# Moving the last small-operation block ("steer") of a row-tile pair ahead of the first mix's output copies on ScalarE

**Profiler page.** How to read it: one execution, slowest core, us unless ns; L and a number is a source line. 1 busy time by engine, 2 the same in 40 slices (tenths; PEclk the granted TensorE clock), 3 DMA queues, 4 the chain that set the end, 5 groups by cost and what they waited for, 6 DMA issues and landing times.

```text
span 1047.6 us, 12795 instructions
## 1 busy us (share of the span) xinstructions
PE 969.1 (93%) x3847; PEld 647.1 (62%) x3847; DVE 891.6 (85%) x2800; ACT 665.8 (64%) x1447; POOL 148.8 (14%) x139
## 2 busy tenths in 40 slices
PE   4899999898899999898989999889989997999997
PEld 3777786587667665575756654346455655646566
DVE  4799997498988999998989107999999999999997
ACT  4555796373677887787862325837695777768302
POOL 0000000111011203123032000320210221020311
PEclk9799999999999999999999999999998999999999
DMA  9503320334102011010100003211110020111102
GB/s 297 198 5 157 161 81 0 121 124 158 41 3 79 1 41 41 1 41 1 41 4 38 1 1 125 81 40 41 41 41 21 21 81 0 41 41 41 40 1 81
DMA packets 14872, 62.14 MB, mean 59 GB/s; under 512 B 2000, under 2 KB 8400, under 8 KB 8400
## 3 DMA queue, kind: packets, MB, share of 16 engines
q1 hardware_dynamic: 14800, 61.30, 16.0%
HBM read 57.10 MB, written 4.19 MB: 59 GB/s over the span
## 4 chain that ended last, share of the span: by engine, by line
DVE 42%; PE 39%; ACT 12%; issue 5%; DMA 1%; DVEq 0%; POOL 0%; SPq 0%; ACTq 0%; POOLq 0%
PE banks L990 23%; DVE mbuf L1360 8%; PE banks L1106 6%; DVE arena L1446 6%; DVE mbuf L1440 4%; DVE nmax L1332 4%; DVE arena L1558 3%; DVE arena L1230 3%; PE banks L980 3%; ACT lifted L756 2%; DVE arena L1234 2%; PE banks L1025 2%; ACT arena L581 2%; PE banks L1011 2%; DVE junk L1367 2%
## 5 line engine op out<-in xcount | busy, mean ns | idle before, releaser
L990 PE MATMUL banks<-arena 128*128 128x256 f32 (+1 forms) x1024 | 351.2, 493 | 5.0 <-issue 2.6
L990 PEld LDWEIGHTS banks<-arena 128*128 128x128 f32 x1024 | 189.8, 192 | 121.5 <-issue 106.7
L990 PE MATMUL banks<-Xn,arena 128*128 128x257 f32 (+1 forms) x1024 | 239.3, 382 | 0.7 <-ACT arena L581 0.7
L990 PEld LDWEIGHTS banks<-Xn,arena 128*128 128x128 f32 x1024 | 188.3, 191 | 35.1 <-issue 10.9
L581 ACT ACTIVATE arena<-banks 128x512 f32<-128x512 f32 (+3 forms) x206 | 103.6, 524 | 132.3 <-PE banks L1011 82.3
L566 POOL TENSOR_TENSOR Xb<-Xb,arena 128x256 f32<-128x256 f32 x94 | 108.5, 1154 | 549.4 <-ACT arena L581 459.0
L1360 DVE SCALAR_TENSOR_TENSOR mbuf<-arena,th 128x2048 uint8<-128x2048 f32 x56 | 134.1, 2432 | 0.9
L1332 DVE TENSOR_REDUCE nmax<-banks 128x1 f32<-128x2048 f32 x32 | 72.9, 2278 | 67.5 <-PE banks L1025 67.5
L1042 PE MATMUL banks<-arena 128*128 128x257 f32 x512 | 117.0, 389 | 7.6 <-DVE arena L1234 7.6
L1446 DVE MAX8 arena<-mbuf 128x8 f32<-128x64 f32 (+1 forms) x768 | 120.7, 233 | 2.2
L1042 PEld LDWEIGHTS banks<-arena 128*128 128x128 f32 x512 | 98.1, 194 | 26.2 <-DVE arena L1234 11.5
(11 more groups left out here) (181 smaller groups left out, 1035.3 us busy)
## 6 DMA issues: line engine op xcount, KB each, us to landing
arena<-in_adj SPq DMA_DIRECT2D x48, 1024.0 KB, 4.8
Xb<-in_x SPq DMA_DIRECT2D x4, 512.0 KB, 7.3
x_scratch<-Xb SPq DMA_DIRECT2D x1, 2048.0 KB, 6.9
Xn<-x_scratch SPq DMA_DIRECT2D x1, 2048.0 KB, 10.8
out<-Xb SPq DMA_DIRECT2D x2, 896.0 KB, 4.2
U12s<-in_L_gnn_U SPq DMA_DIRECT2D x4, 256.0 KB, 9.2
U3s<-in_L_gnn_U SPq DMA_DIRECT2D x2, 256.0 KB, 8.8
arena<-in_L_gnn_W SPq DMA_DIRECT2D x1, 256.0 KB, 4.8
```

What stands on the lines that cost most here:

```text
L990: last = nc.tensor.matmul(pr[:, n % 2, 0:width], panel[:, j * P:(j + 1) * P], right[:, j, 0:width], start=j == 0, stop=j == NT - 1)
```

**Timings so far.**

- median of 3 runs: 1050.02 us (1049.52 to 1051.36)
- profiled execution: 1049.4 us, span 1047.6 us
- TensorE (PE) busy: 969.1 us, 93%
- VectorE (DVE) busy: 891.6 us, 85%
- ScalarE (ACT) busy: 665.8 us, 64%
- chain that ended last: DVE 42%, PE 39%, ACT 12%, issue 5%

**Reference program.**

```python
def _adj_from_feats(Xa, W1, W2, W3):
    Q = Xa @ W1
    K = Xa @ W3
    logits = Q @ W2 @ K.T / TAU
    idx = jnp.argsort(-logits, axis=1)
    vals = jnp.take_along_axis(logits, idx, axis=1)
    csum = jnp.cumsum(jax.nn.softmax(vals, axis=1), axis=1)
    k_i = jnp.sum(csum < P_NUC, axis=1) + 1
    ...
    masked = jnp.where(keep, logits, -jnp.inf)
    return jax.nn.softmax(masked, axis=1)
...
h = jnp.maximum(_layernorm(x, axis=-1), 0.0)
x = x + _L0_gnn_ref(h, adj, ...)
h = jnp.maximum(_layernorm(x, axis=-1), 0.0)
# X = h, S = adj + eye, Rf = S / row sums, Rb = S / row-scaled column sums
for s in range(STEPS):                       # STEPS = 2
    A = _adj_from_feats(Xa, W1, W2, W3)
    Xf = Rf @ Xf
    Xb = Rb @ Xb
    Xa = A @ Xa
    Z = Z + (Xf @ U1[s] + Xb @ U2[s] + Xa @ U3[s])
# layernorm(X + Z) * gamma + beta, added to x
```

**Patch.** In step one, the last steer of the pair is no longer taken ahead of the odd tile's use_mix, but ahead of the even tile's use_mix. It so passes the copies of use_mix a (two) and of the second use_spread (four). No operation is added or left out. This holds for five pairs (the steers of pairs 3 to 7, counted from 0); the earlier steers stay where they were.

```diff
-LIFTS_BEFORE = ({"spread": 1, "mix": 1, "odd_mix": 1, "turn_mix": 1, "odd_use_mix": 1}, {"mix": 1, "odd_mix": 2, "second": 3})
+LIFTS_BEFORE = ({"spread": 1, "mix": 1, "odd_mix": 1, "turn_mix": 1}, {"mix": 1, "odd_mix": 2, "second": 3})
...
                     tasks.append(lifts.pop(0))
                 if lifts:
                     tasks.append(lifts.pop(0))
+        if kind == "use_mix" and t % 2 == 0 and lifts and lifts[0][0] == "steer":
+            tasks.append(lifts.pop(0))
         if kind == "flip" and t % 2 == 0:
             tasks += lifts
             lifts = []
```

**After the run.** About level: a run takes 0.33% less time than it did.

| | before | after |
|---|---|---|
| median of 16 runs | 1050.18 us | 1047.3 us (1044.79 to 1050.04) |
| ratio after / before | | 0.9967, 95% interval 0.9956 to 0.9979 |
| span of the profiled execution | 1047.6 us | 1044.3 us |
| mean granted TensorE clock | 0.976 | 0.979 |

The change is faster by 0.33%, 0.21% to 0.44%; that is 2.2 to 4.6 us of 1050.

A forecast was written before the change was run, and what follows sets the result against it. VectorE and TensorE, neither full, were taken as tied in a loop; three of four steer waits (6.8 - 2.8 = 4.0 us) are saved, 1050.0 - 4.0 = 1046.0 us. With small terms the forecast was 1045.9 us, range 1043.6 to 1048.4.

The forecast's parts named there:

- the steer fits into ScalarE's idle time: Middle pairs of step one: the 2.4 us steer fits almost whole into 2.63 us of idle ScalarE, ending near 443.1 us.
- the copies held back cost little: Use_mix a's copies wait behind the steer; TensorE's second PSUM slot comes up to 2.4 us late; at worst 1051 us.
- three waits count and the fourth does not: VectorE's waits for the last steer: the first three save 4.0 us, the fourth, 2.8 us, nothing, as TensorE sets the pace.
- The period of 43.45 us: Middle pairs of step one: without the 1.35 us wait, VectorE's own work limits the period, about 43.45 us instead of 44.83.
- The clock, named as a small term: Shorter TensorE stalls may raise its granted clock above 0.96 and give up to 2 us more.

**Why the prediction was right, and which term was off.**

**The cause.** VectorE began the threshold search of the next pair only once ScalarE's last steer (a dozen tiny operations that move the threshold) had signalled, and that steer stood behind six copies that waited for TensorE. Taken ahead of them, it runs in ScalarE's idle time, and VectorE begins at once. With the steer moved but its signal alone held back, the time was that of the kernel before (ratio 0.9994, 0.9967 to 1.0022), and the stage, the stretch of pairs that the change acts on, took 224.94 us in the profile, against 224.45 us before and 220.37 us after the change. So the gain of 0.33% comes from VectorE's earlier begin, and the new order of the copies alone shows none.

**That the steer fits into ScalarE's idle time: right.** The forecast put its end at 443.1 us, from 2.4 us of steer in an idle time of 2.63 us. It ended at 443.15 us, and the even use_mix was copied from 443.15 us instead of 443.29 us. VectorE's wait in this pair (1.35 us) became zero.

**That the copies held back cost little: right.** The forecast named it as the strongest way to the other side, up to 1.0 us more where TensorE is the limit. In the last pair TensorE waited 0.20 us for the copies behind the moved steer. With all steers moved but the last, its block there took 6.95 us, and with the last moved as well 7.41 us, both at the full clock: a cost of 0.46 us.

**That three waits count and the fourth does not: right.** With all steers moved but the last the ratio was 0.9955 (0.9924 to 0.9987), and the stage took 219.85 us, no more than with all moved. With only the last steer moved the ratio was 0.9992 (0.9971 to 1.0013). In the last pair TensorE is busy in every microsecond, 44.04 of 44.04 us, so an earlier begin of VectorE is only slack there: from the start of that pair's spread (TensorE's products with the adjacency matrix) to the end of the span it took 509.8 us before, with a wait of 2.80 us, and 509.4 us after, with none.

**The period of 43.45 us: too short by 0.3 us.** Three times 1.35 us were to be saved, 4.0 us. The period became 43.74 us, and three pairs gave 3.29 us. The forecast took VectorE's other work as fixed. But its first probe went from 2.35 to 2.70 us, because it now begins while GpSimd still adds (8.47 us of adds from 443.96 us on), while the second probe stayed at 2.8 us. With these adds cut to 8 of 256 columns both probes took 2.35 us and the period was 42.45 us. This also confirms that VectorE's own work sets the period now. By the Trainium skill, "SBUF — State Buffer", section "SBUF: two separate sides", a VectorE operation with two SBUF inputs and a GpSimd operation that reads SBUF exclude each other for a whole instruction. The trace agrees: each probe reads two SBUF inputs. In the kernel before, an add that started 0.47 us into a probe took 2.46 us instead of 0.73, that probe kept its 2.35 us, and the next one took 2.81 us. After the change, where the adds were running already when the first probe began, both probes were longer, 2.70 and 2.80 us.

**The clock, named as a small term: its gain in the profile is luck as far as the runs tell.** In the last block of use matmuls, where TensorE sets the pace, 527.47 to 534.88 us took 7.41 us, before 529.40 to 537.79 us took 8.39 us. TensorE's clock in it was 1.00 instead of 0.83. That gave about 1.0 us back. The forecast expected a higher clock from shorter stalls of TensorE, and TensorE was indeed idle for 1.28 us ahead of this block instead of 2.85 us. But it was so because the clock had fallen one block earlier, behind 1.94 us of idle: there four matmuls took 3.35 us instead of 1.98 us, at a time when TensorE had to wait for ScalarE anyway. With all steers moved but the last, the last block stood behind 2.85 us of idle and ran at the full clock; with only the last one moved, it stood behind 2.85 us too and took 9.99 us:

```profile
522.41 3.35 PE L1108 MATMUL banks<-U12s,arena 128*128 128x512 f32 x4 [1.94 <-ACT arena L583]
527.47 1.96 PE L1108 MATMUL banks<-U3s,XT 128*128 128x512 f32 x4 [1.28 <-ACT arena L583]
...
530.06 3.75 PE L1109 MATMUL banks<-U3s,XT 128*128 128x512 f32 x4 [2.85 <-ACT arena L584]
```

The 1.0 us made up for 0.35 us of slower probe in the same pair and for most of the 0.7 us missing in the three pairs. So the stage shrank by 4.08 us, close to the 4.0 us of the forecast, by two errors of opposite sign.

**The total.** The measured gain, 0.9967 (0.9956 to 0.9979), is 3.5 us of 1050, with 2.2 to 4.6; the difference of the medians is 2.9 us, to 1047.3 us. The forecast was 1045.9 us, in a range of 1043.6 to 1048.4 us, a gain of 4.1 us, so somewhat too large. In the profiled execution the span fell by 3.3 us: 1.17 us were lost before the changed part with the same instructions there, 4.08 us were gained in it, and the rest moved by 0.4 us.

**What stays open.** How late the unmoved steer is depends on TensorE's clock. With only the last steer moved, two unmoved steers behind blocks at full clock made VectorE wait not at all, and one behind a slower block 1.09 us. With the steer moved VectorE did not wait in either case: in the pair whose block ran at a clock of 0.80, 396.23 to 404.87 us, it began without a wait too. So in these profiles the late steer and the slow block made the wait together, and the move removed it at either clock. But with TensorE's idle time filled with 3.6 us of extra matmuls, the steer unmoved, the time was that of the kernel before (1.0004, 0.9977 to 1.0031), and with the steer moved as well 0.9968 (0.9944 to 0.9992). The extra matmuls also made VectorE wait 1.62 us in a pair in which it had not waited, so they do not separate the two, and the clock's share in an average execution was not measured.

**What to carry to other kernels.**

A tiny block whose result another engine waits for can go ahead of copies that themselves wait for a third engine: where it fits into that wait it costs nothing, and only its end time counts. Of the waits that vanish, count those in the stretch where the waiting engine closes the loop, and none where another engine is full. Then ask what the engine that now starts sooner will run beside: here its first operation met GpSimd's adds and gave back about a quarter of what the earlier begin was worth (0.35 of 1.35 us per pair).

**What the runs showed of the hardware.**

The granted clock after the same idle time was not always the same. Of 17 blocks behind 2.78 to 2.85 us of idle TensorE, in five profiles (before, after, the signal held back, all but the last, the last only), 13 ran below full clock for a part and 4 at full clock. Of the slow ones the one at 485.49 us of the kernel with only the last steer moved, with 3.40 and 3.60 us for its first twelve matmuls, was among the shortest; a fast one took 1.96 and 3.60 us. The profile with the narrow adds has one more such block, a slow one (3.29 us for the first four). Blocks behind 1.2 to 1.7 us of idle all started at full clock, 1.95 to 1.96 us for the four U3s matmuls. Behind 1.94 us of idle four U12s matmuls took 3.35 us in one profile (after the change) and 1.99 us in another (the extra matmuls, steer unmoved). The Trainium skill, "TensorE: Matmul & The Clock Gate", section "What's actually happening", says that the gate follows how busy TensorE has been recently and that its observation runs free of the kernel's start. A fall that depends on where an idle time lies would fit these blocks; no run here moved an idle time alone to test it.

GpSimd's adds of 8 columns cost VectorE nothing that the probes show (2.34 to 2.35 us), while adds of 256 columns cost up to 0.56 us on a probe that they held up (2.70 to 2.91 us instead of 2.35 us). With the change and these adds cut together the kernel was 1.0% faster (ratio 0.9902, 0.9872 to 0.9932), with the change alone 0.33%, so cutting them in step one is worth about 0.65%, twice the change studied.
